# A macaron block on 8 cores: x loaded first, first feed-forward pass in gate and value halves, conv borders and LayerNorm's small steps on GpSimd, tanh gates

**Trace summary.** How to read it: one execution, slowest core, us unless ns; L and a number is a source line. 1 busy time by engine, 2 the same in 40 slices (tenths; PEclk the granted TensorE clock), 3 DMA queues, 4 the chain that set the end, 5 groups by cost and what they waited for, 6 DMA issues and landing times.

```text
span 231.8 us, 6105 instructions; the slowest of 8 cores (229.9 to 231.8 us)
## 1 busy us (share of the span) xinstructions
PE 196.0 (85%) x1889; PEld 124.8 (54%) x1889; DVE 176.9 (76%) x417; ACT 177.9 (77%) x356; POOL 142.7 (62%) x167
## 2 busy tenths in 40 slices
PE   0039889999999989889679778789998989799994
...
DVE  0188887976599999699988999999675766956432
...
DMA packets 9456, 7.47 MB, mean 32 GB/s; under 512 B 4752, under 2 KB 8528, under 8 KB 9424
## 3 DMA queue, kind: packets, MB, share of 16 engines
...
...
## 4 chain that ended last, share of the span: by engine, by line
PE 60%; issue 11%; DVE 10%; POOL 6%; ACT 6%; DMA 5%; SPq 0%; DVEq 0%; ACTq 0%; POOLq 0%
PE bank L537 17%; PE bank L571 9%; DMA dec<-w2T_in 5%; PE bank L724 3%; PE bank L1182 3%; PE bank L1081 3%; PE bank L701 3%; PE bank L1219 2%; PE bank L715 2%; POOL shared L675 2%; PE bank L1159 2%; DVE xc_light L1006 2%; PE bank L1149 2%; PE bank L580 2%; PE bank L1196 2%
## 5 line engine op out<-in xcount | busy, mean ns | idle before, releaser
L537 PE MATMUL bank<-shared,w12T 128*128 128x512 f16 x176 | 41.4, 379 | 1.5 <-DVE shared L660 1.4
L1006 DVE SCALAR_TENSOR_TENSOR xc_light<-bank,cw,xc_light 128x509 f32<-128x509 f32 (+2 forms) x45 | 33.5, 745 | 0.5 <-issue 0.2
L675 POOL TENSOR_TENSOR shared<-shared 128x512 f16<-128x512 f32 (+1 forms) x24 | 28.6, 1195 | 4.4 <-ACT shared L669 4.3
L724 PE MATMUL bank<-xnT,wi 128*128 128x512 f16 x126 | 29.8, 379 | 1.7 <-DVE seam L979 1.6
L537 PEld LDWEIGHTS bank<-shared,w12T 128*128 128x128 f16 x176 | 16.8, 98 | 19.3 <-issue 2.4
L571 PE MATMUL bank<-w3T,shared 128*128 128x256 f16 (+1 forms) x192 | 24.0, 272 | 0.2 <-POOL shared L675 0.2
L660 DVE SCALAR_TENSOR_TENSOR shared<-bank,shared 128x512 f32<-128x512 f32 (+1 forms) x24 | 16.4, 684 | 7.9 <-ACT shared L651 5.6
L571 PEld LDWEIGHTS bank<-w3T,shared 128*128 128x128 f16 (+1 forms) x192 | 18.4, 97 | 6.4 <-issue 1.5
L1237 ACT ACTIVATE XB<-xdt 32x128 f32<-32x128 f32 x64 | 19.6, 307 | 2.3 <-PE bank L1182 1.6
L724 PEld LDWEIGHTS bank<-xnT,wi 128*128 128x128 f16 x126 | 11.9, 98 | 14.4 <-issue 3.1
L487 POOL TENSOR_TENSOR rstdF<-vepsF,mhalf 128x4 f32<-128x4 f32 (+2 forms) x7 | 6.2, 886 | 20.3 <-DVE vepsF L478 20.3
...
## 6 DMA issues: line engine op xcount, KB each, us to landing
...
zs<-mup_in SPq DMA_DIRECT2D x1, 256.0 KB, 12.6
```

What stands on the lines that cost most here:

```text
L537: ins = nc.tensor.matmul(dst[0:n, :], w12T[:, k, col:col + n], xsplit[f][j][:, k, 0:pass_tokens(f)], start=(k == 0 and j == 0), stop=(k == ...
L675: nc.gpsimd.tensor_tensor(low, src, high, ALU.subtract).then_inc(hlo_ready, 1)
L724: ins = nc.tensor.matmul(dst[:], wi16[jw][:, k, col:col + P], xnT[:, jx, k, :], start=(i == 0), stop=(i == len(PRODUCTS) - 1))
L1006: ins = nc.vector.scalar_tensor_tensor(out=dst[:, shift:], in0=src[:, 0:UNIT - shift], scalar=cw[:, n, tap:tap + 1], in1=dst[:, shift:], o ...
```

**Starting point.**

| | us |
|---|---|
| time, median of 3 runs (lowest to highest) | 233.46 (233.38 to 234.19) |
| span of the profiled execution, slowest core (all cores) | 231.8 (229.9 to 231.8) |
| median over what the profiled span shows | 1.7 |
| PE busy, share of the span | 196.0, 85% |
| DVE | 176.9, 76% |
| ACT | 177.9, 77% |
| POOL | 142.7, 62% |

**Task.**

```python
def quantize(w):
    return clip(round(w / (mean(abs(w)) + 1e-8)), -1, 1)

def ffn(x, w1, w2, w3):                       # 256 -> 704 -> 256
    return (sigmoid(x @ quantize(w1).T) * (x @ quantize(w2).T)) @ quantize(w3).T

def mixer(x):                                 # a state-space layer, 64 heads of 8, state 128
    z, xBC, dt = split(x @ W_in * mup)        # 512, 768, 64
    xBC = silu(conv_b + sum(conv_w[:, k] * shifted(xBC, k) for k in range(4)))
    X, B, C = split(xBC)                      # 512, 128, 128
    dt = softplus(dt + dt_bias)
    state = state * exp(-dt * exp(A_log)) + dt * outer(X, B)      # over the tokens
    y = (state @ C + D * X) * silu(z)
    return (y * rsqrt(mean(y * y) + 1e-5) * norm_w) @ W_out

x = x + 0.5 * ffn(layernorm(x))
x = x + mixer(layernorm(x))
x = x + 0.5 * ffn(layernorm(x))
```

**Modification.** It touches these parts:

- **Loads.** x of unit 0 goes first; w1 and w2 come in two halves of 128 input rows each, with a semaphore for each half, and abs and wsum are done by halves. ACT has a first step, `warm`, one tanh of a constant.
- **Weights.** thr sets the thresholds only; `mark` and `quant` work by column block, w3 in two parts. Pass 0 has `gate.0` to `gate.4` on their own (four matmuls each, w1 alone) in four banks, and `up.0.m` is the value half. Tanh results of pass 0 go to xc_light.
- **Gates.** 0.5 (1 + tanh(x/2)) takes the place of the sigmoid; the scale of x is 2^6 instead of 2^11, and the factor 0.5 goes into DOWN. `hid` is (tanh + 1) times the value, one instruction as before.
- **LayerNorm.** `var` goes from DVE; POOL adds epsilon and negates the mean ahead of the pow.
- **Convolution.** ACT copies the first three and, for light units, the last three tokens of each block out of PSUM (`edge`), then starts the rest without bias. conv k = 0 and all seam steps go; conv k = 1 to 3 all cover tokens 3 to 511. POOL computes the border tokens in three small instructions for blocks 0 to 2 and three for the others, eight groups in all. Silu with the bias is one ACT instruction in every unit, and waits for its group's border step.
- **Keepers.** keep.0 and keep.1 are PE's first steps, keep.2 is not called. The clearing of XB on POOL is later, POOL's masks earlier, expA and dmat on ACT elsewhere, and all four lists have a new order.

```diff
     "tensor": parsed("""
-        wsum.0 wsum.1 keep.0 T.0.0 T.0.1 keep.1 keep.2 wsum.2 up.0.0 up.0.1 up.0.2 T.1.0 up.0.3 T.1.1 up.0.4
+        keep.0 keep.1 wsum.0.0 wsum.0.1 T.0.0 T.0.1 wsum.1.0 wsum.1.1 gate.0 gate.1 gate.2 wsum.2.0 up.0.0
+        gate.3 gate.4 up.0.1 up.0.2 up.0.3 up.0.4 T.1.0 T.1.1 up.0.5 down.0.0 down.0.1 down.0.2 up.1.0 wnorm.0.0
...
     "vector": parsed("""
-        stats.F.0 aggr.F.0 var.F.0 thr.0 quant.0 thr.1 quant.1 xlo.0.0 xlo.0.1 stats.F.1 aggr.F.1 var.F.1 thr.2
+        stats.F.0 aggr.F.0 thr.0 mark.0.0 quant.0.0 mark.0.1 quant.0.1 quant.0.2 quant.0.3 quant.0.4 thr.1
+        xlo.0.0 xlo.0.1 mark.1.0 stats.F.1 quant.0.5 quant.1.0 mark.1.1 aggr.F.1 quant.1.1 quant.1.2 hid.0.0
+        thr.2 quant.1.3 quant.1.4 mark.2.0 quant.2.0 hid.0.1 hid.0.2 mark.2.1 quant.1.5 stats.F.2 hid.0.3
+        hid.0.4 aggr.F.2 stats.F.3 hid.0.5 quant.2.1 hid.1.0 winorm hid.1.1 aggr.F.3 hid.1.2 setup res.0
...
     "scalar": parsed("""
-        abs.0 abs.1 apply.F.0 abs.2 xhi.0.0 xhi.0.1 sig.0.0 sig.0.1 apply.F.1 hhi.0.0 hhi.0.1 sig.0.2 xhi.1.0
+        warm abs.0.0 abs.0.1 apply.F.0 abs.1.0 abs.1.1 xhi.0.0 xhi.0.1 abs.2.0 sig.0.0 sig.0.1 sig.0.2 hhi.0.0
...
+        hhi.2.3 hhi.2.4 apply.M.1 sig.2.5 sig.3.0 c.0.4 dts.0.7 silu.0.0 hhi.2.5 hhi.3.0 silu.0.1 silu.0.2
+        silu.0.3 t.1.0 sig.3.1 sig.3.2 t.1.1 seg.0.0 hhi.3.1 dt.1.0 hhi.3.2 sig.3.3 dts.1.2 dts.1.3 dts.1.4
+        dts.1.5 dts.1.6 c.1.0 dts.1.7 hhi.3.3 sig.3.4 silu.0.4 sig.3.5 c.1.1 hhi.3.4 hhi.3.5 c.1.2 apply.M.2
+        silu.1.0 silu.1.1 silu.1.2 B.0.0 c.1.3 c.1.4 t.2.0 t.2.1 apply.M.3 silu.1.3 silu.1.4 t.3.0 t.3.1 seg.1.0
...
+        decays.7 c.3.5 decays.8 decays.9 seg.2.0 decays.10 decays.11 B.2.0 decays.12 decays.13 silu.3.0 silu.3.1
+        silu.3.2 silu.3.3 silu.3.4 silu.3.5 z.3.1 z.3.0 decays.14 decays.15 decays.16 decays.17 decays.18
...
         def ln_power(pool, kind, n):
...
+            nc.gpsimd.tensor_scalar(veps[:, cols], mv[:, cols, 1], LN_EPS, None, ALU.add).then_inc(ln_pow[kind], 1)
+            nc.gpsimd.tensor_scalar(shift[:, cols], mv[:, cols, 0], -1.0, None, ALU.mult).then_inc(ln_pow[kind], 1)
...
+        def pe_gate(pe, m):
...
+            pe.wait_ge(wq_r[0], m + 1)
+            for k in range(KH):
+                for j in range(2):
+                    ins = nc.tensor.matmul(bank[m % 4][:], w12T[:, k, 2 * m * P:(2 * m + 1) * P], xsplit[0][j][:, k, :],
+                                           start=(k == 0 and j == 0), stop=(k == KH - 1 and j == 1))
+            ins.then_inc(gate_r, 1)
...
-            nc.scalar.activation(dst, src, ACT.Sigmoid, scale=1.0 / XS).then_inc(sig_ready, 1)
+            nc.scalar.activation(dst, src, ACT.Tanh, scale=0.5 / FS).then_inc(sig_ready, 1)
...
-                nc.scalar.activation(dst[:, TAPS - 1:], src[:, TAPS - 1:], ACT.Identity, scale=cw[:, n, TAPS - 1:TAPS],
-                                     bias=cb[:, n:n + 1]).then_inc(cinit_r, 1)
+                if u < OWN:
...
+                    nc.scalar.activation(kept, ends, ACT.Copy)
+                else:
+                    nc.scalar.activation(edge[:, u, n, EDGE:], src[:, 0:EDGE], ACT.Copy)
+                nc.scalar.activation(dst[:, EDGE:], src[:, EDGE:], ACT.Copy,
+                                     scale=cw[:, n, TAPS - 1:TAPS]).then_inc(cinit_r, 1)
...
+        def act_conv_silu(act, u, n):
+
+            front_read_wait(act, ("c", u, n))
+            act.wait_ge(edge_step, edge_steps(u, [lo <= n < hi for lo, hi in EDGE_GROUPS].index(True)) + 3)
             src = xc[:, n, :] if u == OWN else xc_light[:, n, :]
...
+            nc.scalar.activation(src, src, ACT.Silu, bias=cb[:, n:n + 1]).then_inc(silu_a, 1)
...
+        def pool_edge(pool, u, part):
...
+            pool.wait_ge(cinit_r, conv_at(u, hi - 1) + 1)
...
+            nc.gpsimd.tensor_tensor(products, windows, cw[:, lo:hi].unsqueeze(2).broadcast_to([P, hi - lo, EDGE, TAPS]),
+                                    ALU.mult).then_inc(edge_step, 1)
+            pool.wait_ge(edge_step, base + 1)
+            nc.gpsimd.tensor_tensor(sums, products[:, :, :, 0:2], products[:, :, :, 2:4], ALU.add).then_inc(edge_step, 1)
+            pool.wait_ge(edge_step, base + 2)
+            dst = (xc if u == OWN else xc_light)[:, lo:hi, 0:EDGE]
+            nc.gpsimd.tensor_tensor(dst, sums[:, :, :, 0], sums[:, :, :, 1], ALU.add).then_inc(edge_step, 1)
...
+            load_x(0)
             for i, w in enumerate((w1T, w2T)):
-                sp.dma_start(wst[i].rearrange("p (k n) -> p k n", k=KH),
-                             w.rearrange("(k p) n -> p k n", p=P)).then_inc(wl[i], 16)
-                if i == 0:
-                    load_x(0)
+                for k in range(KH):
+                    sp.dma_start(wst[i][:, k * FF:(k + 1) * FF], w[k * P:(k + 1) * P, :]).then_inc(wl[i][k], 16)
...
+            def act_warm(act):
+                act.wait_ge(ones_r, 1)
+                nc.scalar.activation(ms[0][:], ones[:, 0:1], ACT.Tanh)
```

More of the change, by code:

```diff
@@ L41 @@
 LCT = Q + 1
+EDGE = TAPS - 1
+EDGE_GROUPS = ((0, 3), (3, CT))
 BLK = 32
@@ L104 @@
+        xt.2 bg.1 diag.0 xt.3 yoff.1 yst.1 tds.1 turn.0 bg.2 skipx.1 diag.1 yoff.2 yst.2 out.0 bg.3 tds.2
+        skipx.2 diag.2 turn.1 out.1 z.3.3 yst.3 yoff.3 skipx.3 turn.2 diag.3 out.2 T.4.0 turn.3 T.4.1 out.3
+        up.4.0 up.4.1 tt.0 up.4.2 up.4.3 down.4.0 tt.1 up.4.4 up.4.5 down.4.1 down.4.2 up.5.0 up.5.1 down.4.3
+        up.5.2 down.4.4 up.5.3 up.5.4 down.4.5 down.5.0 down.5.1 up.5.5 down.5.2 down.5.3 down.5.4 down.5.5
     """),
     "vector": parsed("""
-        stats.F.0 aggr.F.0 var.F.0 thr.0 quant.0 thr.1 quant.1 xlo.0.0 xlo.0.1 stats.F.1 aggr.F.1 var.F.1 thr.2
@@ L148 @@
+        decays.19 btok.0 xb.0 z.3.2 btok.1 xb.1 btok.2 sqr.0 gt.0 w3last xb.2 sqr.1 btok.3 gt.1 xb.3 z.3.3 gt.2
+        sqr.2 apply.F.4 xhi.4.0 sqr.3 gt.3 xhi.4.1 apply.F.5 sig.4.0 sig.4.1 hhi.4.0 hhi.4.1 sig.4.2 apply.F.6
+        xhi.5.0 sig.4.3 hhi.4.2 xhi.5.1 hhi.4.3 sig.4.4 sig.4.5 hhi.4.4 hhi.4.5 sig.5.0 sig.5.1 hhi.5.0 sig.5.2
         hhi.5.1 hhi.5.2 sig.5.3 sig.5.4 hhi.5.3 hhi.5.4 sig.5.5
@@ L352, in macaron_program @@
         thr_r = sem("thresholds_ready")
-        wneg_r, wq_r = sem("w_negative_marked"), sem("w_quantized")
+        wneg_r, wq_r = ([sem(f"w{i + 1}_{what}") for i in range(3)] for what in ("negative_marked", "quantized"))
+        gate_r, ones_r = sem("first_gates_ready"), sem("ones_set")
         w3last_r = sem("w3_last_rows_widened")
@@ L1487, in clear_blocks @@
             def clear_blocks(pool):
-                pool.wait_ge(wq_r, 3)
+                for i in range(3):
+                    pool.wait_ge(wq_r[i], CH if i < 2 else 2)
                 fp.memset(XB[:], 0.0).then_inc(zero, 1)
-            steps = {"pow": ln_power, "hlo": pool_hlo, "silu": pool_conv_silu, "decay": pool_light_decay,
+            steps = {"edge": pool_edge, "pow": ln_power, "hlo": pool_hlo, "decay": pool_light_decay,
                      "clear": clear_blocks, "bmask": block_mask, "make": lambda pool, i: makers[i](pool), "xlo": pool_split_x, "xnlo": pool_xn_low,
```

397 lines of the change are left out of this document (191 added, 206 removed).

**Effect.** Change in run time: -2.8%.

The changed kernel takes **227.13 us** (median of 4 runs, 226.46 to 227.91) against 233.42 for the kernel before on the same chip: ratio 0.9723, 95% interval 0.9692 to 0.9755, so 6.3 us faster where 9.5 were forecast. Its profiled execution spans 225.9 us on core 0 (221.7 to 225.9 over the cores).

The account below looks back on a forecast made before the run. No engine bounds the whole: TensorE waits at the start, bounds 35.63 to 83, and shares the middle with VectorE and ScalarE. 3.0 + 0 + 5.7 + 0.5 + 0.3 = 9.5 us off 233.46 gives 224.0, range 219 to 228.

Parts of the forecast that it names:

- the middle: 83 to 155 us: fewer VectorE steps and table loads, leading engine at 61.0 us, filling 0.92; 5.7 us won.
- the rest and the end: From 155 us on: regrouped steps and one table load less, 0.5 and 0.3 us won.
- The start: Ahead of 35.63 us: x first brings pass 0 to 17.5, the second pass to 33.6; 3.0 us won.
- The full stretch: 35.63 to 83 us: TensorE is the bound with no idle to give; 0 us.
- the last table load: The load at 210.32 us, between pass 4's first up and its gate, goes; 0.3 us won.
- the regrouping: From 155 us: decays, z.3.3 and diag regrouped, ScalarE's wait for GpSimd products removed; 0.5 us won.
- (b): Start gives nothing: abs served before apply, gates at the lower level, second pass at 35 or later; 227.0 us, chance 0.11.
- (a): Middle unchanged, the bound only passing from VectorE to ScalarE; 229.7 us, chance 0.17.
- (c): Slower: eight silu groups wait for GpSimd's border steps, decisive from 1.35 us each; 236.0 us at 1.5; chance 0.11.
- (d): Much faster: middle as dense as 35.63 to 83, TensorE idling 1.4, clock high for the gates; 215.5 us, chance 0.06.
- (e): Silu and exp alternate, so table loads stay at 13; 226.8 us, counted within the forecast's 0.55.

Follow-up runs that it names:

- e1: The changed kernel with its 21 keepers moved later, nine ahead of the transposes and twelve ahead of gate.0: 225.24 us, ratio 0.9647.
- e2: The changed kernel with wimup later on GpSimd, quant.1.5 ahead of w3's marks and the W_in scaling chain one step later: 228.87 us, ratio 0.9809.
- e3: The changed kernel with the edits of e1 and e2 together: 226.91 us, ratio 0.9733.
- e8: e1 with wimup behind GpSimd's last low split of pass 0, quant.1.5 ahead of w3's marks, W_in's followers later still: 234.96 us, ratio 1.0064.
- e9: e1 with quant.1.5 alone moved, right behind quant.1.4 on VectorE, GpSimd left as it is: 226.43 us, ratio 0.9703.
- e12: e1 with 66 small VectorE steps put back as dummies, each reading its block's PSUM bank, nobody waiting for them: 232.17 us, ratio 0.9955.
- e5: e1 with sigmoid gates in place of tanh, constants to match and order kept: 239.82 us, ratio 1.0243.

**Why the prediction was right, and where it was wrong.**

**Direction and range held; the size was 9.5 against 6.3 us.** By stages (medians over the cores): up to the first dt +3.0 forecast, -0.5 found; the middle 5.7 forecast, 7.2 found; the rest and the end 0.8 forecast, -0.3 found. The start alone missed by 3.5 us; that the total lies no further off is owed to the 1.5 by which the middle gave more.

**The start: the step that failed** is "VectorE's queue over the same steps ... should not outlast the 14.24 us between the two passes now, of which it works 11.62". The first gate came at 17.25, as forecast (17.5), and the gates ran at the lower level, as forecast (4.89 us; 2.0 counted, 2.1 shown by e1). But VectorE works 16.54 us in that stretch, because they are not the same steps: w2's marking and quantizing, which stood ahead of the first `up`, fell into it when pass 0 began sooner and w2 did not. Of the 4.9 us by which VectorE works longer, they are some 3.3, and about 1.8 is standing still beside GpSimd (0.9 each at 28.34 and 29.79); I had counted neither. TensorE then waits 1.98 us for quant.1.5, on every core, and 24 down matmuls take 4.29 instead of 2.7 us, as on six of the eight: 2.0 + 1.6 = 3.6 us, against the 19.07 - 16.1 = 3.0 by which the stretch is longer than my sum. Four orders that remove or move this wait (e2, e3, e8, e9) were each slower than the kernel that they edit: GpSimd's wimup and halves, VectorE's products and W_in's scaling are due within the same fourteen us.

The Trainium skill (TensorE: Matmul & The Clock Gate, "What's actually happening"), weighed in the prediction, has the array fall back after idling and rise only after sustained work. By that rule the early keepers are spent in vain, and the trace and e1 agree: 0.22 us a keeper ahead of x, and 2.1 us returned where the same keepers run ahead of the transposes and the gates. The second fall, behind the transposes at 28.16 and the wait of 1.98 us, I had not foreseen; two cores have the same wait without it.

**The full stretch** gave 0, as forecast: TensorE is busy 46.68 of 46.68 us.

**The middle: the mechanism was right, the term too small.** The step was 61.0/0.92 = 66.3. VectorE came to 58.15 (60.6 forecast) and ScalarE to 58.75 (61.0 forecast) in 64.80 us, a filling of 0.91, so the factor held and both loads were over-counted. Line 860 starts a convolution in 0.68 and 0.70 us where line 805 took 0.77 and 0.78, which for 15 of them is 1.3 us, and the four Dmat steps (1.3 us) moved out. e12 prices the removed steps at the whole gain, and e5 prices ScalarE's time in the same stretch at four fifths of its length, which is what VectorE's slots come to. So neither engine leads alone, as my sum had ScalarE do: work added to either comes out in the time, and the gain needed both to stay short.

**The rest and the end** gave nothing. The 0.3 us of the last table load and the 0.5 of the regrouping don't show: windows of 50 us at that place leave TensorE 3.35 us idle, 2.7 before. On this core the granted clock is 0.97 there, which was 1.00; the seven others show 1.00 and gain nothing either, so it isn't the reason. From the last decay on TensorE now waits 0.9 us for the low part of x (line 676) and 0.9 for ScalarE's gT (line 1293), where in the kernel before it waited 1.3 for VectorE's state S (line 1324) and 0.5 for the low part (636). No run priced these, and the cause stays open.

**Rivals.** (b), the start gives nothing, is what happened there: its sign, the second pass at 35 or later, appeared (36.32), and its 227.0 lies next to 227.13, which is luck: the start came out 0.5 worse than (b) has it, the middle 1.5 better and the end 1.1 worse. Its reason, abs ahead of apply, was not the cause. (a) fell: the middle moved by 7.2. (c) fell: ScalarE's silu waits 0.3 us in all for the border steps of GpSimd, not 1.35 a group, as the last of the three takes 0.2:

```profile
L981 POOL TENSOR_TENSOR xc_light<-g x6: 198/202/371, 77.5 to 128.5; 128x9 f32<-128x9 f32 x3, 128x6 f32<-128x6 f32 x3
...
  ACT xc_light L953: 0.3, 1
```

(d) fell: TensorE idles 5.1 us in the middle, not 1.4, and the clock was low for the gates. (e) fell: there are 10 loads, the assumption that I had marked as such, so silu's table serves tanh as well.
